# Attention plus channel mix: the causal mask of the maximum pass as one matmul per part, and k stored as four rows of halves

**Profiler page.** The page is one execution under the profiler, slowest core; times in us unless marked ns, Lnnn a source line. Parts: engine busy times, 40 slices in busy tenths (PEclk is TensorE's granted clock), DMA queues, the critical chain, the costliest instruction groups (busy, mean ns, idle before and its releaser), DMA issues.

```text
span 391.4 us, 8969 instructions
## 1 busy us (share of the span) xinstructions
PE 339.7 (87%) x3184; PEld 196.0 (50%) x3184; DVE 309.1 (79%) x486; ACT 235.5 (60%) x432; POOL 164.9 (42%) x284
## 2 busy tenths in 40 slices
PE   5977969999999999999999999999999884977710
PEld 2533535555556555555556555655555433644600
DVE  2886898688888988888989888898888325499974
ACT  2332313476767777677777676777767763655533
POOL 8554621334433443343433443334333330466633
PEclk9998985699999999999999999999999996599975
DMA  4599990223433232322432333233240100000007
GB/s 147 180 277 334 322 313 26 60 61 89 107 76 84 62 83 70 94 63 64 103 83 60 85 91 77 58 86 78 69 103 5 31 0 2 1 0 0 3 0 215
DMA packets 25850, 35.83 MB, mean 92 GB/s; under 512 B 5328, under 2 KB 15312, under 8 KB 25808
## 3 DMA queue, kind: packets, MB, share of 16 engines
q1 hardware_dynamic: 25808, 35.28, 31.9%
HBM read 22.15 MB, written 12.58 MB: 89 GB/s over the span
## 4 chain that ended last, share of the span: by engine, by line
PE 68%; DVE 11%; issue 6%; SPq 4%; DMA 3%; ACT 3%; POOL 2%; DVEq 1%; POOLq 0%; ACTq 0%
PE ps_av L425 20%; PE single L387 16%; PE pair L348 12%; PE pair L334 7%; PE single L451 2%; DVE nmax L652 2%; PE single L434 2%; PE pair L298 2%; PE single L376 2%; DMA sin<-in_rope_sin 2%; PE single L441 1%; DMA xt<-in_x_t 1%; PE single L496 1%; DVE x L737 1%; DVE rot_b L648 1%
## 5 line engine op out<-in xcount | busy, mean ns | idle before, releaser
L553 ACT ACTIVATE probs<-single 128x512 f32<-128x512 f32 x320 | 173.5, 597 | 76.6 <-PE single L387 74.9
L652 DVE TENSOR_REDUCE nmax<-pair 128x8 f32<-128x1024 f32 (+2 forms) x160 | 190.5, 1221 | 30.3 <-PE pair L334 29.9
L892 POOL TENSOR_SCALAR_AFFINE_SELECT probs<-probs 128x512 f32<-128x512 f32 x128 | 80.0, 637 | 151.3 <-ACT probs L553 151.2
L387 PE MATMUL single<-qa,ka 64*128 64x384 f32 (+3 forms) x512 | 87.7, 374 | 2.2 <-ACT probs L553 1.4
L425 PE MATMUL ps_av<-probs,vs 128*32 128x512 f32 (+3 forms) x1024 | 89.5, 445 | 0.1
L387 PEld LDWEIGHTS single<-qa,ka 64*128 64x128 f32 x512 | 48.4, 190 | 64.3 <-ACT probs L553 55.6
L348 PE MATMUL pair<-ka,qa 62*128 62x512 f32 (+3 forms) x512 | 74.5, 356 | 5.0 <-DVE nmax L652 2.6
L334 PE MATMUL pair<-future,halves 64*128 64x256 bf16 (+1 forms) x640 | 59.9, 263 | 0.0
L348 PEld LDWEIGHTS pair<-ka,qa 62*128 62x128 f32 x512 | 46.4, 195 | 15.1 <-issue 6.0
L298 PE MATMUL pair<-xt,wqk_t 128*128 128x512 f32 x64 | 32.5, 655 | 9.9 <-DMA xt<-in_x_t 9.9
L425 PEld LDWEIGHTS ps_av<-probs,vs 128*32 128x32 f32 x1024 | 22.3, 108 | 20.3 <-issue 15.2
(11 more groups left out here) (73 smaller groups left out, 309.4 us busy)
## 6 DMA issues: line engine op xcount, KB each, us to landing
ka<-k_rows SPq DMA_DIRECT2D x128, 64.0 KB, 2.6
qa<-q_rows SPq DMA_DIRECT2D x128, 64.0 KB, 2.7
q_rows<-split SPq DMA_DIRECT2D x8, 512.0 KB, 4.1
k_rows<-split SPq DMA_DIRECT2D x8, 512.0 KB, 4.2
xt<-in_x_t SPq DMA_DIRECT2D x8, 256.0 KB, 4.9
k_rows<-split SPq DMA_DIRECT2D x8, 256.0 KB, 4.7
z_all<-in_x SPq DMA_DIRECT2D x8, 256.0 KB, 3.0
out<-z_all SPq DMA_DIRECT2D x4, 512.0 KB, 4.3
```

Source lines behind the costliest of these rows:

```text
L387: return pe.matmul(bank_of("p2", n, t)[:, at:at + T - 128 * j], ka[rows, cc, tok + 128 * j:tok + 128 * j + 128], qa[rows, cc, tok + 128 * ...
L553: act.activation(probs[:, n % 2, t, :], bank_of("p2", n, t)[:, :], ACT.Exp, scale=SCALE).then_inc(S["exp_done"], 1)
L652: return dve.tensor_reduce(dst, src, AX.X, ALU.max, negate=True)
L892: pool.affine_select(out=view, in_=view, compare_op=ALU.is_ge, fill=0.0, base=0, pattern=[[0, view.shape[1]], [1, 128]], channel_multiplie ...
```

**Old kernel.**

| quantity | value |
|---|---|
| median of 3 runs | 393.4 us (392.5 to 393.57) |
| the profiled execution's own time | 393.15 us |
| span of the profile | 391.4 us |
| PE busy | 339.7 us (87%) |
| DVE busy | 309.1 us (79%) |
| ACT busy | 235.5 us (60%) |
| POOL busy | 164.9 us (42%) |

**Computes.**

```python
# x: (8, 512, 128); 16 heads of 8; W_r and mu_r scaled up in the inputs
q, k, v = split(x @ W_qkv.T)               # q and k are rotated (RoPE)
scores = (q @ k.T) / sqrt(8)               # per batch and head, 512 x 512
scores = where(causal, scores, -inf)
x = layernorm(x + (softmax(scores) @ v) @ W_out.T)
x_prev = x shifted by one token
r = sigmoid((mu_r*x + (1-mu_r)*x_prev) @ W_r.T)
k = (mu_k*x + (1-mu_k)*x_prev) @ W_k.T
out = layernorm(x + r * (square(relu(k)) @ W_v.T))
```

**Change tried.** The mask of the first pass was made with two matmuls per part, one for each half of the 128 keys, of a 0/1 matrix with a matrix of -1e30. It becomes one matmul per part, over 64 products of powers of two. GpSimd builds the two constants with eight selections over 128 columns where it had four over 256. In DRAM, k is kept as four rows of halves where it had three, so that a group's k rows come back with one DMA per part, and its q rows with one DMA per part that reads them twice.

```diff
-    k_rows = nc.dram_tensor("k_rows", (B, 3, 128, T), f32, kind="Internal").ap()
+    k_rows = nc.dram_tensor("k_rows", (B, 4, 128, T), f32, kind="Internal").ap()
-        halves = sb("halves", [128, 2, 128], bf16)
-        future = sb("future", [128, 2, 128], bf16)
+        of_query = sb("of_query", [128, 128], bf16)
+        of_key = sb("of_key", [128, 128], bf16)
-        LOADS = 8 * 16
+        LOADS = 4 * 16
@@ def load(n), on the queue of SyncE
                 for a in range(2):
-                    def rows(parts, first):
-                        return parts[bb, first:first + 2].rearrange("r (d h) t -> (r d) (h t)", d=HD)[
-                            :, (G * cc + 2 * a) * T:(G * cc + 2 * a + 2) * T]
-                    for w in range(2):
-                        to = slice(64 * a + 16 * w, 64 * a + 16 * w + 16)
-                        sp.dma_start(ka[to, cc, :].bitcast(f32), rows(k_rows, w)).then_inc(qk_ld[cc], 16)
-                        sp.dma_start(qa[to, cc, :].bitcast(f32), rows(q_rows, 0)).then_inc(qk_ld[cc], 16)
+                    to, at = slice(64 * a, 64 * a + 32), (G * cc + 2 * a) * T
+                    def rows(parts):
+                        return parts[bb].rearrange("r (d h) t -> (r d) (h t)", d=HD)[:, at:at + 2 * T]
+                    sp.dma_start(ka[to, cc, :].bitcast(f32), rows(k_rows)).then_inc(qk_ld[cc], 16)
+                    sp.dma_start(qa[to, cc, :].bitcast(f32),
+                                 rows(q_rows).unsqueeze(0).to_broadcast((2, 2 * HD, 2 * T))).then_inc(qk_ld[cc], 16)
@@ parking of the halves
-                sp.dma_start(k_rows[n, 2], split[:, 1, s, 0].bitcast(f32)).then_inc(parked[1][s], 16)
+                sp.dma_start(k_rows[n, 2:4].rearrange("a p t -> p a t"),
+                             split[:, 1, s, ::-1].bitcast(f32)).then_inc(parked[1][s], 16)
@@ TensorE
-            def causal(bank, a, to):
+            def causal(a, to):
                 rows = slice(64 * a, 64 * a + 64)
-                for k in range(2):
-                    mask = future[rows, k, :]
-                    if len(to.shape) == 3:
-                        mask = mask.unsqueeze(1).to_broadcast((64, 2, 128))
-                    mm = pe.matmul(to, halves[rows, k, :], mask, start=False, stop=(k == 1), skip_group_check=True)
-                return mm
+                keys = of_key[rows, :]
+                if len(to.shape) == 3:
+                    keys = keys.unsqueeze(1).to_broadcast((64, 2, 128))
+                return pe.matmul(to, of_query[rows, :], keys, start=False, stop=True, skip_group_check=True)
@@ GpSimd, ahead of the first rotation
-            for a in range(2):
-                rows = slice(64 * a, 64 * a + 64)
-                for tile, op, fill in ((halves, ALU.not_equal, 1.0), (future, ALU.is_ge, NEG)):
-                    last = pool.affine_select(out=tile[rows], in_=tile[rows], compare_op=op, fill=fill, base=0,
-                                              pattern=[[64, 2], [-1, 128]], channel_multiplier=1)
-                last.then_inc(S["masks"], 1)
-                pool.wait_ge(S["masks"], a + 1)
+            for k in range(2):
+                for a in range(2):
+                    rows = slice(64 * a, 64 * a + 64)
+                    after(pool, S["masks"], 4 * k + 2 * a)
+                    pool.affine_select(out=of_query[rows], in_=of_query[rows], compare_op=ALU.is_ge,
+                                       fill=(-2.0 ** 12, 0.0)[k], base=k - 1, pattern=[[-1, 128]],
+                                       channel_multiplier=2).then_inc(S["masks"], 1)
+                    pool.affine_select(out=of_key[rows], in_=of_key[rows], compare_op=ALU.not_equal,
+                                       fill=(2.0 ** -38, 2.0 ** 38)[k], base=k, pattern=[[-1, 128]],
+                                       channel_multiplier=2).then_inc(S["masks"], 1)
+            pool.wait_ge(S["masks"], 8)
```

More of the change, by code:

```diff
@@ L16 @@
 EPS = 1e-5
-NEG = -1.0e30
 SCALE = float(HD) ** -0.5
@@ L311, in _ @@
             pe.wait_ge(S["v_ready"], B)
-            pe.wait_ge(S["masks"], 2)
+            pe.wait_ge(S["masks"], 8)
             pe.wait_ge(S["consts_in"], 16)
@@ L354, in first_pass @@
                     for a in range(2):
-                        mm = causal(banks, a, banks[:, 512 * a + 384:512 * a + 512])
+                        mm = causal(a, banks[:, 512 * a + 384:512 * a + 512])
                 elif use[0] == "B":
@@ L361, in first_pass @@
                     for a in range(2):
-                        mm = causal(banks, a, banks[:, 512 * a:512 * a + 512].rearrange(
+                        mm = causal(a, banks[:, 512 * a:512 * a + 512].rearrange(
                             "p (k q) -> p k q", q=128)[:, 0:4:3])
@@ L842, in _ @@
             pool.memset(qa[:, :, :].bitcast(f32), 0.0).then_inc(S["rows_set"], 1)
-            pool.memset(halves[:, :, :], 0.0).then_inc(S["fills"], 1)
-            pool.memset(future[:, :, :], 0.0).then_inc(S["fills"], 1)
+            pool.memset(of_query[:, :], -2.0 ** 88).then_inc(S["fills"], 1)
+            pool.memset(of_key[:, :], 0.0).then_inc(S["fills"], 1)
             pool.wait_ge(S["fills"], 7)
-            for a in range(2):
-                rows = slice(64 * a, 64 * a + 64)
-                for tile, op, fill in ((halves, ALU.not_equal, 1.0), (future, ALU.is_ge, NEG)):
-                    last = pool.affine_select(out=tile[rows], in_=tile[rows], compare_op=op, fill=fill, base=0,
-                                              pattern=[[64, 2], [-1, 128]], channel_multiplier=1)
-                last.then_inc(S["masks"], 1)
-                pool.wait_ge(S["masks"], a + 1)
+            for k in range(2):
[9 more added lines that the diff above has]
+            pool.wait_ge(S["masks"], 8)
             def rotate(m, i, s):
```

**Predicted.** TensorE was taken to set the middle stage's pace, with DMA engines 80% busy in the first stage; 393.4 - 10 (mask) + 2 (added k writes) gave about 385.5 us, range 379 to 392 us.

**Effect.** New time over old: 1.0846, so slower.

The changed kernel takes 426.74 us (median of 4 runs, 424.43 to 430.69) against 393.49 us before, a ratio of 1.0846 with an interval of 1.0742 to 1.095. The forecast was 385.5 us.

A forecast was written before the change was run, and what follows sets the result against it.

The forecast's parts named there:

- In the middle stage the loads are issued steps ahead and shouldn't matter: Middle stage: q and k loads are issued steps before use, so their change was charged no time.
- The halved number of issues of loads, between the parkings, gives some of it back: First stage: fewer load issues recover part of the up to 8 us of added k transfers; 2 us charged.
- The charge of 2 us for the writes of the fourth row of k: First stage: 2.1 MB more writes, up to 8 us of transfers, partly off the path, so 2 us charged.
- The prediction's way to 396 us: First stage bound by writes: 8 us delay the middle stage, TensorE gains only 5; slower by over 0.3% had chance 0.09.
- The gain of the mask: Middle stage: halved mask matmuls save 0.37 us a step, 12 us over 32 steps, 9 to 10 counted on.

**Why the prediction was wrong.**

**The main cause.** The change loads the q rows of a part (two of a group's four heads) with one DMA that reads 16 rows of 4 KB twice, a transfer shaped 2 x 16 x 1024, in place of two of 16 rows. By the trace's DMA share that transfer runs on two of the 16 DMA engines. With this load put back and all else of the change kept, the kernel took 386.96 us instead of 426.74; with this load alone put into the kernel before, it took 437.0 us (one run) against 390.74. In both kernels with this load the DMA share rests at 0.12 to 0.13 of 16 engines in several stretches, with 48 to 53 GB/s, and 0.125 of 16 engines is two. Another kernel kept the two DMAs of 16 rows and 64 KB and only set the two rows of halves apart in DRAM, so that the outermost size became 2 with nothing read twice; it took 430.38 us (one run), with the same share. So the double reading isn't needed for the loss; the outermost size of 2 is what the two slow loads share.

**"In the middle stage the loads are issued steps ahead and shouldn't matter" is the step that failed.** The middle stage takes 32 groups of heads, one in each step. A group's q and k rows are reloaded only when the second pass of the group that used the buffer four earlier is through, and the first pass that needs them comes about one step later. At the 50 GB/s that move at that share the 256 KB of q of a group take 5.2 us (an estimate), and in the trace a q load holds the chain of waits for 7.54 us ahead of the first pass, where a step without output work took 7.4 us before. Between 82 and 300 us q loads hold 16.8% of the chain after the change, in five such pieces. The 32 steps, from the first exponential to the last, took 21.5 us longer.

**The waits were not those of the q rows alone.** The 8 KB transfers of the maxima, which the second pass needs at once, went from 0.9% to 18.0% of that stretch of the chain; a piece lasted up to 5.35 us there (1.92 before). They are written to two partitions, so they too have an outermost size of 2. The Trainium skill, page "DMA: Bandwidth & Descriptors", section "Why a DMA increments its semaphore by 16 and not by 1", says that a transfer from this kind of queue on fewer than 16 engines takes the lowest-numbered ones; by that the maxima would share both engines with the q loads. The trace names no engine; that they wait exactly there is argued from their delays and not shown.

**"The halved number of issues of loads, between the parkings, gives some of it back" looked at the wrong quantity.** The fewer and larger loads were priced by their issues and bytes, of which the first fall and the second stay. How many engines a load of the new shape gets was not asked. In the first stage the x tiles were issued behind q loads and writes: two of them held the chain of waits for 10.42 and 7.98 us, where the x load at the place of the first held it for 5.28 before. TensorE stood idle for 6.25 us, its granted clock was 0.50 from 36 to 38 us, and the first exponential came 12.5 us later.

**The charge of 2 us for the writes of the fourth row of k was not the fault.** With that row and the merged k loads beside the new mask, and the q load as before, the kernel took 386.96 us; with the new mask alone 387.53 us, and the single times of the two overlap. So row and merged loads together cost nothing that shows. The first exponential was 0.9 us later (65.7 against 64.8 us), and the steps gave it back. The prediction's way to 396 us, in which the added writes hold up the first stage, falls with that.

**The gain of the mask had the right sign and was about three times too large.** Forecast were 9 to 10 us, out of 12 that 0.37 us in each of 32 steps make; the new mask alone gained 3 us (387.53 against 390.74, ratio 0.9924, interval 0.9885 to 0.9964); in its trace the 32 steps, from the first exponential to the last, are 4.3 us shorter, and four steady steps take 31.22 us instead of 31.91, a gain of 0.17 us a step. The starts of neighbouring groups of matmuls were read as time won, and part of that wasn't on the path: in a step compared in both traces, the later matmuls of the second pass have to wait for an exponential that ends 1.63 us after the earlier ones start, 1.62 us before the change, whatever the masks between them cost. The same lengths stand in three of every four steps from 82 to 250 us. Where the rest of the missing gain went was not followed.

**What to carry to other kernels.**

Before DMAs are merged, look at the outermost size of both sides of the transfer, after dimensions that lie side by side are joined: here a broadcast of 2 in front took a load that landed in 2.7 us down to a DMA share of two engines of 16, and a gap in DRAM did the same. In a profile the sign is a DMA share that rests at a simple fraction of 16 engines while someone waits, and small transfers that suddenly take several microseconds. And a matmul that is taken out between two passes of a ring of buffers is only worth what the ring's other engine leaves of it: here 0.17 us of 0.37 in a step.

**What the runs showed of the hardware.**

At a DMA share of 0.12 to 0.13, two engines of 16, 48 to 53 GB/s were moved, about 25 GB/s for each (an estimate); in the fullest 2 us of the first stage of the changed kernel it was 397 GB/s at a share of 1.04. The cost of such a load spread to other transfers of the same queue: in the chain of waits 8 KB of maxima took up to 5.39 us (1.92 before the change) and 256 KB of x up to 10.42 us (5.28 for the x load at the same place before). Moving two rows of halves apart in DRAM, with the DMAs the same in number and bytes, cost 40 us (430.38, one run, against 390.74).
